# Eight of twelve normalized tiles of a long round transposed on VectorE and by DMAs by way of DRAM

**Trace summary.** One profiled execution on the slowest core, in us unless ns is written; L12 is line 12 of the kernel. 1 busy time (PEld: TensorE's weight loads), 2 busy tenths in 40 slices (PEclk: granted clock), 3 DMA queues, 4 the chain that ended last, 5 costly groups with the idle time before them and its releaser, 6 DMA issues.

```text
span 2737.3 us, 55236 instructions
## 1 busy us (share of the span) xinstructions
PE 2689.7 (98%) x22208; PEld 1957.6 (72%) x22208; DVE 1787.4 (65%) x5152; ACT 1180.1 (43%) x2197; POOL 528.4 (19%) x820
## 2 busy tenths in 40 slices
PE   7999999999999999999999999999999999999999
PEld 6677766776777776777767777777777766776776
DVE  8866676667666665656656666675756766676643
ACT  6454544454344443444434444334343544353422
POOL 0012212222131302112030220302113131313100
PEclk9999999999999999999999999999999999999999
DMA  5100000000000000000000000000000000000000
GB/s 202 62 19 7 19 7 3 7 19 22 1 9 17 24 1 3 22 1 24 2 5 21 11 15 1 7 18 21 5 17 9 17 9 2 9 17 17 2 9 16
DMA packets 51407, 47.71 MB, mean 17 GB/s; under 512 B 36304, under 2 KB 36304, under 8 KB 50640
## 3 DMA queue, kind: packets, MB, share of 16 engines
q1 hardware_dynamic: 51152, 44.19, 5.1%
HBM read 26.35 MB, written 9.44 MB: 13 GB/s over the span
## 4 chain that ended last, share of the span: by engine, by line
PE 88%; DVE 7%; issue 2%; ACT 2%; POOL 0%; DMA 0%; DVEq 0%; ACTq 0%; POOLq 0%
PE psum L1127 26%; PE psum L1129 26%; PE psum L1128 26%; PE psum L1287 2%; PE psum L1263 2%; PE psum L1299 2%; PE psum L1150 1%; DVE arena L959 1%; DVE arena L961 1%; ACT arena L844 1%; PE psum L1300 1%; DVE arena L954 1%; PE psum L1245 1%; DVE ss L888 1%; DVE arena L1038 1%
## 5 line engine op out<-in xcount | busy, mean ns | idle before, releaser
L1127 PE MATMUL psum<-arena,WU 128*128 128x256 f16 x2048 | 558.3, 273 | 1.5 <-DVE WU L900 1.5
L1127 PE MATMUL psum<-arena,WG 128*128 128x256 f16 x2048 | 558.2, 273 | 1.5 <-DVE arena L954 1.5
L1129 PE MATMUL psum<-arena,WG 128*128 128x256 f16 x2048 | 558.1, 273 | 0.0
L1129 PE MATMUL psum<-arena,WU 128*128 128x256 f16 x2048 | 558.0, 272 | 0.0
L1128 PE MATMUL psum<-arena,WG 128*128 128x256 f16 x2048 | 558.0, 272 | 0.0
L1128 PE MATMUL psum<-arena,WU 128*128 128x256 f16 x2048 | 557.9, 272 | 0.0
L959 DVE SCALAR_TENSOR_TENSOR arena<-arena,psum 128x256 f32<-128x256 f32 x512 | 215.0, 420 | 424.8 <-ACT arena L844 422.2
L844 ACT ACTIVATE arena<-psum,tscale 128x256 f32<-128x256 f32 x512 | 242.1, 473 | 563.6 <-PE psum L1129 562.6
L1127 PE MATMUL psum<-WD,arena 128*128 128x512 f16 x1024 | 388.9, 380 | 5.9 <-DVE WD L1088 4.3
L1129 PE MATMUL psum<-WD,arena 128*128 128x512 f16 x1024 | 388.4, 379 | 0.0
L1128 PE MATMUL psum<-WD,arena 128*128 128x512 f16 x1024 | 388.4, 379 | 0.0
(11 more groups left out here) (147 smaller groups left out, 4359.3 us busy)
## 6 DMA issues: line engine op xcount, KB each, us to landing
arena<-in_L_attn_x SPq DMA_DIRECT2D x16, 512.0 KB, 3.7
arena<-arena SPq DMA_DIRECT2D x128, 64.0 KB, 2.1
out<-arena SPq DMA_DIRECT2D x16, 512.0 KB, 2.8
WD<-in_L_ffn_w_up SPq DMA_DIRECT2D x4, 1024.0 KB, 6.3
arena<-in_L_ffn_w_down SPq DMA_DIRECT2D x4, 1024.0 KB, 8.5
WD<-in_L_ffn_w_gate SPq DMA_DIRECT2D x3, 1024.0 KB, 7.1
arena<-in_L_attn_w_qkv SPq DMA_DIRECT2D x1, 3072.0 KB, 10.2
WD<-in_L_ffn_w_gate SPq DMA_DIRECT2D x2, 512.0 KB, 4.2
```

The costliest lines, as they stand in the source:

```text
L1127: T_.matmul(o, lhs(0), rhs(0), start=first, stop=False)
L1129: return T_.matmul(o, lhs(1), rhs(0), start=False, stop=last)
```

**Timings so far.**

| what | value |
| --- | --- |
| time, median of 3 runs | 2738.82 us (2738.73 to 2738.93) |
| the profiled execution's own time | 2739.15 us |
| its span | 2737.3 us |
| TensorE busy | 2689.7 us, 98% |
| VectorE busy | 1787.4 us, 65% |
| ScalarE busy | 1180.1 us, 43% |
| GpSimd busy | 528.4 us, 19% |
| share of TensorE in the chain that ended last | 88% |

**Task.**

```python
x = L0_attn_x                                   # (8, 512, 512) f32
x = x + 0.5 * ffn(layernorm(x), w_gate, w_up, w_down)
x = x + attn(layernorm(x), w_qkv, w_out, q_gain)
x = x + 0.5 * ffn(layernorm(x), w_gate, w_up, w_down)

def ffn(x, w_gate, w_up, w_down):               # hidden 2048
    return (silu(x @ w_gate.T) * (x @ w_up.T)) @ w_down.T

def attn(x, w_qkv, w_out, q_gain):              # 16 heads of 32, causal
    q, k, v = split(x @ w_qkv)
    q, k = unit_norm(q), unit_norm(k)           # then rope on even heads
    logits = einsum("bshd,bthd->bhst", q, k) * q_gain
    return (softmax(causal(logits)) @ v).reshape(B, S, D) @ w_out
```

**Patch.** For 32 of the 96 normalized tiles (by_dma: eight of the twelve of each long round) TensorE's four transposes are replaced. VectorE writes the normalized tile in another order of columns (`BLOCKS`), turns it in squares of 32 by 32 in place (`blocks`), SyncE writes the result to a DRAM tensor and reads it back with the squares at their places in four DMAs (`fetch`), and the split reads SBUF in place of PSUM. The stages of such a pair of tiles are spread over 24 places of the side queue in place of 8 (SLOW and APART in place of PACE and 3). The tables MANY and FEW are changed in some entries. Left out below, but for its definition: the removal of FUSED, whose test held for every batch, and of the constant identb, which no product used.

```diff
@@ -82,6 +82,8 @@
     X = [xa, xb]
     xn = [words("xn"), words("qt", 0, D)]
     xn += [WQ.rearrange("p s k n -> p (s k n)").bitcast(F32)[:, i * D:(i + 1) * D] for i in range(2)]
+    BLOCKS = words("xn").rearrange("p (c k n) -> p k c n", c=4, k=KC)
+    TURNED = words("xn").rearrange("p (a n) -> p a n", a=4)
     XT = [halves(n).rearrange("p (s k n) -> p s k n", s=2, k=KC) for n in ("xt", "xt2")]
 
     YT0, YT1 = (halves("yt", 0, 2 * S).rearrange("p (s k n) -> p s k n", s=2, k=2),
...
@@ -206,12 +207,11 @@
     KSEG = {0: 0, 1: 512, 3: 896, 2: 1024}
     QBANKS, KBANKS = ((3,), (2, 0), (1,)), ((0,), (1, 3), (2,))
     PCOLS = (slice(0, 512), slice(512, SW))
-    FUSED = range(B)
     OUT_BANK = (2, 0, 1, 2)
 
     names = """c_in raw0 half0 raw1 raw2 raw3 down_in qkv_in out_in c_made wscaled wsent w_tr w_hi w_lo
         dn_tr dn_st gmax_in gmax_all scales wd_hi wd_lo sel_done pro_hi pro_lo dve_pro pool_pro
-        x_in0 x_in1 stored0 stored1 x1_done x2_done out_ready var_ready rstd_ready xn_done xt_ps xt_hi xt_lo
+        x_in0 x_in1 stored0 stored1 x1_done x2_done out_ready var_ready rstd_ready xn_done xt_ps xt_hi xt_lo xt_turned xt_out xt_in
         qk_ps v_ps qs_done sq_done vhi_done vlo_done ssq_ready r_ready qn_done rope_done
         st_hi st_lo qt_ps kt_ps qt_ev kt_ev qt_dup kt_dup s1_ps smax_done mst_done mt_ps mt_copied mrow_done
         s2_ps exp_done cut_done phi_done plo_done pv_ps y_read ynorm_done yt_ps yt_hi yt_lo op_ps
...
@@ -220,6 +220,7 @@
 
     STEPS = 2 * HC
 
+    TURN = nc.dram_tensor("turn", (4, P // 4, 4, P), F32, kind="Internal").ap()
     PARK = nc.dram_tensor("park", (2, TH, D), F32, kind="Internal").ap()
     EARLY, LATER = (2, 0, 1), (B - 3, 1, 0)
     HALVES = [(0, 0, 0), (0, 0, 1), EARLY, (1, 0, 0), (1, 0, 1), (0, 1, 0), (0, 1, 1), (2, 0, 0)]
...
@@ -257,6 +258,10 @@
         if j >= n:
             units = [sum(units, [])]
         return [u for u in units if u]
+
+    def by_dma(b, u, t):
+
+        return u == 0 and 3 <= b <= 6 or u == 1 and t < 2 and 3 <= b <= 6 or u == 2 and t >= 2 and 1 <= b <= 4
 
     def order():
 
...
@@ -290,10 +295,11 @@
 
             stage = {}
             for i, t in enumerate(tiles):
-                for n, name in zip(PACE, ("stats", "norm", "turn", "split")):
-                    stage.setdefault(3 * i + n, []).append((name, b, u, t))
+                dma = by_dma(b, u, t)
+                for n, name in zip(*((SLOW, ("stats", "norm", "blocks", "fetch", "split")) if dma else (PACE, ("stats", "norm", "turn", "split")))):
+                    stage.setdefault((APART if dma else 3) * i + n, []).append((name, b, u, t))
             for n in range(max(stage) + 1):
-                side.append((after, sorted(stage.get(n, []), key=lambda x: ("split", "turn", "norm", "stats").index(x[0]))))
+                side.append((after, sorted(stage.get(n, []), key=lambda x: ("split", "fetch", "turn", "blocks", "norm", "stats").index(x[0]))))
 
         def next_side():
             _, stages = side.pop(0)
...
@@ -521,12 +527,13 @@
 
     WHEN = 34
     LOAD, LEFT, PACE = 9, 3, (0, 2, 3, 4)
+    SLOW, APART = (0, 2, 3, 7, 12), 11
     SHORT = (0, 1, 6, 7)
-    MANY = {"qk": 1.32, "qk first": 1, "ends": 1.92, "stack": 2, "v first": 1.25, "turned": 1, "max first": 0.4,
+    MANY = {"qk": 1.06, "qk first": 1, "ends": 3.6, "stack": 1.6, "v first": 1.25, "turned": 1, "max first": 0.48,
             "maxima": 1, "max rows": 1, "scores": 1, "exp": 1.5, "high": 1, "low": 1, "max": 1,
-            "head": 1, "end": 0.8, "end values": 0.5, "out 0": 2, "out 1": 2, "out 2": 1.5, "out 3": 1,
+            "head": 1, "end": 1.0, "end values": 0.5, "out 0": 1.6, "out 1": 2, "out 2": 1.5, "out 3": 1,
             "dup": 3}
-    FEW = {"qk": 1, "qk first": 2, "ends": 2.4, "stack": 2, "v first": 2.25, "turned": 1, "max first": 0.32,
+    FEW = {"qk": 1.5, "qk first": 2, "ends": 2.4, "stack": 2, "v first": 2.25, "turned": 1, "max first": 0.32,
            "maxima": 1, "max rows": 0.8, "scores": 0.8, "exp": 1.2, "high": 0.56, "low": 0.8, "max": 0.56,
            "head": 0.56, "end": 0.8, "end values": 1, "out 0": 1.25, "out 1": 1.25, "out 2": 1, "out 3": 1.5,
            "dup": 3}
...
@@ -534,11 +541,14 @@
     norms = [stage[1:] for stage in ORDER if stage[0] == "norm"]
     place_of_norm = {norm: k for k, norm in enumerate(norms)}
 
+    turned_by = {False: [n for n in norms if not by_dma(*n)], True: [n for n in norms if by_dma(*n)]}
+    place_of_turn = {n: k for way in turned_by.values() for k, n in enumerate(way)}
+
     def xn_of(b, u, t):
 
         if (b, u) == (0, 0) and t < 2:
             return 2 + t
-        return t % 2 if (b, u) in ((0, 0), (B - 1, 2)) else 0
+        return t % 2 if (b, u) in ((0, 0), (B - 1, 2)) and not by_dma(b, u, t) else 0
 
     def tile_no(b, hf, t):
         return (2 * b + hf) * TT + t
...
@@ -652,7 +662,17 @@
                 sp.wait_ge(s["kt_ev"], tile_no(b, hf, t) + 1)
                 sp.dma_start(KT[2 * HD:ST, :, c], KT[HD:2 * HD, :, c]).then_inc(s["kt_dup"], 16)
 
-            run({"store": store, "load": load, "stack high": stack_high})
+            def blocks(b, u, t):
+                sp.wait_ge(s["xt_turned"], place_of_turn[b, u, t] + 1)
+                sp.dma_start(TURN.rearrange("a i c n -> (a i) (c n)"), words("xn")).then_inc(s["xt_out"], 16)
+
+            def fetch(b, u, t):
+
+                sp.wait_ge(s["xt_out"], 16 * (place_of_turn[b, u, t] + 1))
+                for c in range(4):
+                    sp.dma_start(TURNED[32 * c:32 * (c + 1)], TURN[:, :, c].rearrange("a i n -> i a n")).then_inc(s["xt_in"], 16)
+
+            run({"store": store, "load": load, "blocks": blocks, "fetch": fetch, "stack high": stack_high})
             for th in range(2):
                 sp.wait_ge(s[f"stored{th}"], 16 * len(STORES[th]))
 
...
@@ -771,7 +791,6 @@
                 nc.scalar.activation(KT[ST:ST + MR, g::GH, :], ones, ACT.Copy, scale=pick[ST:ST + MR, g:g + 1]).then_inc(s["sel_done"], 1)
 
             def split(b, u, t):
-                act.wait_ge(s["xt_ps"], place_of_norm[b, u, t] + 1)
                 th = t // 2
                 if (b, u, th) == (1, 0, 1):
                     act.wait_ge(s["gu_ps"], place_of_step[2, 0, 2 * HC - 1] + 1)
...
@@ -785,7 +804,12 @@
                     act.wait_ge(s["gu_ps"], place_of_step[b - 2, 1, HC * (th + 1) - 1] + 1)
                 elif u == 2:
                     act.wait_ge(s["op_ps"], TT * (b + 1))
-                nc.scalar.activation(xt_of(b, u, t)[:, 0], ps(3).rearrange("p (k n) -> p k n", k=KC), ACT.Copy).then_inc(s["xt_hi"], 1)
+                if by_dma(b, u, t):
+                    act.wait_ge(s["xt_in"], 64 * (place_of_turn[b, u, t] + 1))
+                    nc.scalar.activation(xt_of(b, u, t)[:, 0].rearrange("p k (a n) -> p k a n", a=4), TURNED.rearrange("p a (k n) -> p k a n", k=KC), ACT.Copy).then_inc(s["xt_hi"], 1)
+                else:
+                    act.wait_ge(s["xt_ps"], place_of_turn[b, u, t] + 1)
+                    nc.scalar.activation(xt_of(b, u, t)[:, 0], ps(3).rearrange("p (k n) -> p k n", k=KC), ACT.Copy).then_inc(s["xt_hi"], 1)
 
             def qk_out(b, hf, t):
                 i, b2 = tile_no(b, hf, t), t % 2
...
@@ -945,13 +969,24 @@
                 dve.wait_ge(s["rstd_ready"], k + 1)
                 if xn_reader[i]:
                     wait(*xn_reader[i])
-                xn_reader[i] = "xt_ps", k + 1
-                V_.tensor_scalar(xn[i], x_of(b, u, t), mv[:, 2 * t:2 * t + 1], rstd[:, t:t + 1], ALU.subtract, ALU.mult).then_inc(s["xn_done"], 1)
+                xn_reader[i] = ("xt_lo", k + 1) if by_dma(b, u, t) else ("xt_ps", place_of_turn[b, u, t] + 1)
+                to, of = xn[i], x_of(b, u, t)
+                if by_dma(b, u, t):
+                    to, of = BLOCKS, of.rearrange("p (k c n) -> p k c n", k=KC, c=4)
+                V_.tensor_scalar(to, of, mv[:, 2 * t:2 * t + 1], rstd[:, t:t + 1], ALU.subtract, ALU.mult).then_inc(s["xn_done"], 1)
+
+            def blocks(b, u, t):
+                dve.wait_ge(s["xn_done"], place_of_norm[b, u, t] + 1)
+                V_.transpose(xn[0], xn[0]).then_inc(s["xt_turned"], 1)
 
             def split(b, u, t):
                 dve.wait_ge(s["xt_hi"], place_of_norm[b, u, t] + 1)
                 xt = xt_of(b, u, t)
-                V_.tensor_tensor(xt[:, 1], ps(3).rearrange("p (k n) -> p k n", k=KC), xt[:, 0], ALU.subtract).then_inc(s["xt_lo"], 1)
+                if by_dma(b, u, t):
+                    xt = xt.rearrange("p s k (a n) -> p s k a n", a=4)
+                    V_.tensor_tensor(xt[:, 1], TURNED.rearrange("p a (k n) -> p k a n", k=KC), xt[:, 0], ALU.subtract).then_inc(s["xt_lo"], 1)
+                else:
+                    V_.tensor_tensor(xt[:, 1], ps(3).rearrange("p (k n) -> p k n", k=KC), xt[:, 0], ALU.subtract).then_inc(s["xt_lo"], 1)
 
             def gated(j):
                 g, u = ps(4 + j % 2, 0, TH), ps(4 + j % 2, TH, TH)
```

(18 more changed lines are left out.)

**Outcome.** About level: a run takes 0.29% less time than it did.

The changed kernel takes 2730.87 us (median of 7 runs, 2730.60 to 2732.04), beside 2738.93 us for the kernel before in the same job: 8.1 us less, ratio 0.9971 with a 95% interval of 0.9962 to 0.9980. The prediction was 2727.2 us, in a range of 2723.8 to 2733.5 us.

What follows compares the result with a forecast made beforehand. The prediction took TensorE to bound the long rounds: 2738.8 us, less 14.1 us for the removed turns, plus 2.5 us given back by thinner filling, makes 2727.2 us, in a range of 2723.8 to 2733.5 us.

Steps and rivals of the forecast that it cites:

- TensorE bounds the long rounds, so its work comes off the end: Long rounds, 1200 to 2100 us: TensorE is busy 299.40 of each 300 us, so removed work not returned as waits shortens the time.
- A turn is 0.44 us, 14.1 us in all: TensorE's four f32 transposes of a normalized tile: 0.44 us of the chain of waits, 32 tiles, 14.1 us off.
- VectorE's turn, estimated at 0.6 us, lies off the path: VectorE's added 32 by 32 transpose per tile: 0.6 us, 5 us a round, with over a third of VectorE free.
- The trips by DRAM are covered by the places given: Write and read-back of turned tiles: 2 to 4 us each, covered by four and five FFN pieces of 1.7 us each.
- The way to the slower side, splits that come before their data: 0.6 us lost at each of 32 tiles, 2744 us: Splits ahead of their DMA stop tanh and hidden parts on in-order ScalarE and VectorE; chance of slower overall 0.05.
- The give-back of 2.5 us for the thinner filling: Side queue, 24 stages per tile pair instead of 8: some 15 pieces run before attention, thinner filling returns 2.5 us over four rounds.

**Why the prediction was right, and where it was off.**

**The main cause.** TensorE bounds this kernel. With a wait taken as the time from one matmul's start to the next one's beyond the usual step for its shape, the change took 128 f32 transposes at 109 ns off, 14.0 us, and put some 6 us of new waits on: the kernel went from 2738.93 to 2730.87 us (ratio 0.9971, 0.9962 to 0.9980), 8.1 us less. The two traces have 6.8 us of new waits, of which 0.8 us stand in the start-up, where the order of work is the same, and 6.0 us in the rounds. The waits come for the most part from the order of the stages: with the new order and tables, but all turns still on TensorE, the kernel took 2743.67 us beside 2739.1 us, 4.6 us slower (ratio 1.0017, 1.0008 to 1.0026) with no work added. Going from that kernel to the changed one takes off 12.8 us of 14.0.

**TensorE bounds the long rounds, so its work comes off the end.** Right in direction, too simple as a rate. In the same order of work as before, with three of the four transposes left out in the 32 tiles, 7.5 us came off for 10.5 us removed (by the interval 4.7 to 10.4 us), and the trace has 3.3 us of new waits. A busy share of 299.40 us in 300 says that TensorE rarely stands still, not that all of its work is the bound: the turn of K waited for the PSUM bank that the normalized tile's split held (2.7 us, 1.0 us before), and the transposes had filled a part of that wait. That one wait is gone in the changed kernel, whose splits read SBUF.

**A turn is 0.44 us, 14.1 us in all.** Right: 14.0 us by the steps of the trace.

**VectorE's turn, estimated at 0.6 us, lies off the path.** Right, as far as the runs can tell. It takes 0.705 us. With it left out the kernel took 2730.43 us, 0.4 us less, for 22.6 us of VectorE's work; the waits of the rounds fell by 0.9 us in the trace. The Trainium skill, page "VectorE: DVE Perf Modes", section "The three transpose paths", says that VectorE turns a 4 by 4 grid of separate 32 by 32 blocks and not 128 by 128. That is why this kernel needs the DMAs to put the squares in place; the page gives 311 ns for 128 x 128 of bf16, the trace 705 ns for four such blocks in f32.

**The trips by DRAM are covered by the places given.** Right: ScalarE's split never waited for them in the changed kernel, which has 24 places in the queue for a pair of tiles. Each transfer lands 2.0 us after its issue (median), at the low end of the 2 to 4 us assumed; the whole way from VectorE's turn to the split needs at least 5.3 us and had 10.0 us or more. The Trainium skill, page "DMA: Bandwidth & Descriptors", section "Anatomy of one DMA — SWDGE (gpsimd) path", gives a DMA on GpSimd's path a fixed part of about 2.0 us and adds its bytes over 436 GB/s, by which 256 KB would take an estimated 2.6 us. The transfers here are issued by SyncE, another path; the trace agrees with the fixed part and not with the added one, with a median of 2.0 us for 64 KB and for 256 KB alike.

**The way to the slower side, splits that come before their data: 0.6 us lost at each of 32 tiles, 2744 us.** It exists, and the places given were what kept it away: with 16 places for a pair of tiles in place of 24, ScalarE waited 26.1 us at 19 of 32 splits, and the kernel took 2736.44 us, 5.6 us more than with 24. That is an estimated 0.3 us for each late split, half of what was presumed. The 2744 us also left out the give-back of 2.5 us that the forecast itself had; with it they would be 2746.4 us.

**The give-back of 2.5 us for the thinner filling.** This is the step that was off. A tile pair's stages take 24 places of the queue where they took 8, and the prediction had some 15 pieces run before the attention for it; the program has 16 more ahead of the third projection of Q and K. But the give-back was 6 us (14.0 less 8.1). Its size had been picked rather than worked out: at the rates that the prediction named, 1.2% lost in thinly filled rounds and 0.2% in full ones, four rounds of 330 us filled as thinly would lose 13 us. That the result still lay in the range is due to the range's width above the sum.

Of the 6 us, the order with its tables measures 4.6 us by the run with the turns on TensorE; by its trace 2.5 us stand in round 2, whose whole attention begins 16 pieces late and gets 155 pieces where it had 171, and 2.1 us in rounds 3 to 5. The sum had spread one size of loss over four rounds and missed that round 2 pays most: in the changed kernel 3.0 us, beside some 1 us in each of rounds 3 to 5. The late start is about half of that: with the two tiles of batch 1's second FFN, which stand ahead of it in the queue, put back on TensorE, so that round 2 starts where it did, its waits fell by 1.4 us, the turns came back with 0.9 us, and the time stayed at 2730.78 us.

The rest, 1.2 us by the times of the run with the turns on TensorE and the changed kernel (1.5 us by the waits of their rounds), the sum did not have. VectorE's turn accounts for 0.4 us of it by time and 0.9 us by waits; that the remainder is filler that TensorE lost fits the run with three transposes left out, but no run shows it for the changed kernel.

**What the new tables do.** Nothing that the times can tell: with the old ones the kernel took 2731.32 us, with gains and losses by round that nearly cancel.

**What stays open.** The waits of one long round move among the stages of the attention from kernel to kernel by 0.2 to 1 us, and but for half of round 2's share no run parts the order's cost between the late start and the thinner filling of each round; the kernel with fewer places brought late transfers with it. Nor is the 4.6 us quite the order's share in the changed kernel: 1.5 us of it are waits of the product with V for the bank that a split holds (4.5 us with the turns on TensorE, 3.0 us before and after the change), while the waits for the maxima are 2.0 us longer in the changed kernel than in that one (9.5 and 7.5 us).

**What to carry to other kernels.**

Work that leaves the bounding engine is to be priced at less than its time, even where that engine is busy for 99.8% of a stretch (here 7.5 us came off for 10.5 us of work in an unchanged order): look at what the next instructions behind it wait for, and whether the work was filler in front of that wait. A slower way round for the same data costs places in an order of work that is shared by all engines; count how far every other stage is pushed back, round by round; here the round that also started late paid most, 3.0 us where others paid some 1 us. A transfer whose wait never shows in the trace may still have been paid for, in the places that keep it hidden.

**What the runs showed of the hardware.**

An f32 transpose of 128 x 128 steps at 109 ns on TensorE, as 256 columns of f16 do, where one of f16 steps at 56 ns. VectorE's 32 by 32 transpose of 128 x 512 f32 takes 705 ns, beside 541 ns for the normalization of as many elements and 689 ns for the split's subtraction. One write of 256 KB to DRAM and the four reads of 64 KB that follow it take 5.3 us at the least up to the reader's start, of which 1.7 us are the issues of the four reads on one queue.
